# One scan and one multiplication over both channel halves in a recurrence's first chunk, and an earlier store of its first rows

### What is the reference?

```python
dA  = jnp.minimum(jnp.exp(delta[..., None] * A[None, None]), 1.0)
dBu = delta[..., None] * Bm[:, :, None, :] * u[..., None]
def step(h, inp):                          # one piece of 32 tokens
    dAk, dBuk, Ck = inp
    log_dA = jnp.log(jnp.maximum(dAk, 1e-08))
    cum    = jnp.cumsum(log_dA, axis=1)
    cum_dA = jnp.exp(jnp.minimum(cum, 20.0))
    inv    = jnp.exp(-jnp.minimum(jnp.maximum(cum, -20.0), 20.0))
    states = cum_dA * (h[:, None] + jnp.cumsum(dBuk * inv, axis=1))
    yk     = (states * Ck[:, :, None, :]).sum(-1)
    return (states[:, -1], yk)
```

### What does the change do?

In the first 16 steps scanP writes two banks (4 and 5) in one instruction of 1024 columns, and mulW works in place on both; their calls for the second half return at once. The start pattern is copied to bank 3 too, beside the one in bank 2, so that the wide scan has 1024 columns of it. scanX stays one instruction for each half and reads bank 4 or 5. From step 16 on everything is as before. SyncE issues the store of the first chunk's B and C rows ahead of fourteen weight and constant loads, where it stood behind them.

```diff
+BOTH = 16
@@ vector_program, start
                 e.tensor_copy(bank(2), starts[:, :]).then_inc(S("edge"), 1)
+                w.wait_ge(S("p_row"), 1)
+                e.tensor_copy(bank(3), starts[:, :]).then_inc(S("edge"), 1)
@@ vector_program
             def scanP(k, g):
                 w.wait_ge(S("clamp"), k + 1)
-                w.wait_ge(S("edge"), 4)
+                w.wait_ge(S("edge"), 5)
+                if k < BOTH:
+                    if g == 0:
+                        w.wait_ge(S("p_z"), 2)
+                        w.wait_ge(S("sX"), 2 * k)
+                        e.tensor_tensor_scan(out=flat(PS[:, 4:6, :]), data0=flat(PS[:, 2:4, :]), data1=flat(ab[k % 3]),
+                                             initial=0.0, op0=ALU.max, op1=ALU.mult).then_inc(S("sP"), 2)
+                    return
                 w.wait_ge(S("sX"), 2 * k + g)
@@
             def mulW(k, g):
                 w.wait_ge(S("sP"), 2 * k + g + 1)
                 w.wait_ge(S("wB"), k + 1)
+                if k < BOTH:
+                    if g == 0:
+                        wide = flat(PS[:, 4:6, :])
+                        e.scalar_tensor_tensor(out=wide, in0=wide, scalar=1.0, in1=flat(wb[k % 4]), op0=ALU.min,
+                                               op1=ALU.mult).then_inc(S("mW"), 2)
+                    return
@@ scanX
-                e.tensor_tensor_scan(out=pb[k % 2][:, g, :], data0=ab[k % 3][:, g, :], data1=bank(3),
+                e.tensor_tensor_scan(out=pb[k % 2][:, g, :], data0=ab[k % 3][:, g, :],
+                                     data1=bank(4 + g if k < BOTH else 3),
@@ sync_program, behind the expert weights and ahead of the attention weights
+            w.wait_ge(S("p_row"), 1)
+            e.dma_start(bc[0], row[0:32, :]).then_inc(S("d_bc"), 16)
             for nm_ in ("Wq", "Wk", "Wv", "out"):
                 e.dma_start(W[nm_][:, :], A[f"L1_attn_{nm_}_w"]).then_inc(S("d_att"), 16)
...
-            def start():
-                w.wait_ge(S("p_row"), 1)
-                e.dma_start(bc[0], row[0:32, :]).then_inc(S("d_bc"), 16)
```

More of the change, by code:

```diff
@@ L2607, in group_rows @@
                                 nd[G, 8 * hh:8 * hh + 8].rearrange("i k x -> k i x")).then_inc(S("d_row"), 16)
-            scan_order(IDLE | dict(start=start, prolog=prolog, rows=rows, gates=gates, ffn=ffn, kside=kside, qside=qside,
+            scan_order(IDLE | dict(prolog=prolog, rows=rows, gates=gates, ffn=ffn, kside=kside, qside=qside,
                                    turned=lambda: group_rows(0, first_n3), keys=keys))
```

### What did one profiled run look like?

One profiled execution on the slowest core, in us unless ns is written; L12 is line 12 of the kernel. 1 busy time (PEld: TensorE's weight loads), 2 busy tenths in 40 slices (PEclk: granted clock), 3 DMA queues, 4 the chain that ended last, 5 costly groups with the idle time before them and its releaser, 6 DMA issues.

```text
span 1457.6 us, 22845 instructions
## 1 busy us (share of the span) xinstructions
PE 1263.3 (87%) x8436; PEld 502.6 (34%) x8436; DVE 1223.8 (84%) x1566; ACT 1031.2 (71%) x1827; POOL 674.1 (46%) x773
## 2 busy tenths in 40 slices
PE   5555789988976996888789999999999999999996
PEld 2211334343443443333322222222222222223896
DVE  3999988898989875465899999999999999972764
ACT  5542489768846844552369998999899998998554
POOL 1889878977978775524333003000020004430374
PEclk8776889999988997999779999999999999999998
DMA  7222232223322412350232115100010000011023
GB/s 228 87 88 72 65 89 80 88 73 87 94 66 57 108 45 49 86 96 31 46 88 53 31 31 85 24 2 3 2 23 3 2 2 2 22 37 47 21 76 118
DMA packets 83609, 84.15 MB, mean 58 GB/s; under 512 B 15529, under 2 KB 59050, under 8 KB 83498
## 3 DMA queue, kind: packets, MB, share of 16 engines
q1 hardware_dynamic: 80884, 77.47, 21.0%
q0 software_dynamic: 2496, 5.13, 1.1%
q10 hardware_dynamic: 118, 0.10, 0.0%
HBM read 66.45 MB, written 16.23 MB: 57 GB/s over the span
## 4 chain that ended last, share of the span: by engine, by line
PE 50%; DVE 25%; ACT 9%; issue 8%; POOL 7%; DMA 1%; DVEq 0%; POOLq 0%; SPq 0%; ACTq 0%
DVE mx L1942 14%; PE PS L1171 13%; PE PS L1159 7%; PE PS L860 5%; PE PS L869 5%; PE PS L1123 5%; PE PS L812 3%; POOL D L2168 2%; PE PS L1241 2%; PE PS L1256 2%; DVE D L1696 1%; ACT D L1370 1%; DVE PS L1675 1%; ACT L1370 1%; PE PS L778 1%
## 5 line engine op out<-in xcount | busy, mean ns | idle before, releaser
L1557 ACT ACTIVATE aa<-PS 128x512 f32<-128x512 f32 x1024 | 552.1, 597 | 56.0 <-PE PS L1159 45.9
L1942 DVE TENSOR_REDUCE mx<-PS 128x2 f32<-128x1024 f32 x480 | 551.3, 1215 | 8.9 <-PE PS L1123 6.6
L1171 PE MATMUL PS<-aa,D 128*32 128x256 f32 x4096 | 321.3, 391 | 1.5 <-ACT aa L1557 0.6
L1159 PE MATMUL PS<-D 54*128 54x512 bf16 x1024 | 214.0, 389 | 10.2 <-ACT aa L1557 8.5
L1123 PE MATMUL PS<-D 51*128 51x512 bf16 x960 | 192.6, 386 | 11.2 <-DVE mx L1942 10.1
L2305 POOL CAST n<-nm 16x128 bf16<-16x128 f32 x15 | 4.3, 284 | 357.3 <-ACT nm L1539 357.3
L869 PE MATMUL PS<-xnT,f_w 128*128 128x512 f32 x288 | 159.1, 646 | 6.3 <-ACT HB L1397 5.6
L1675 DVE TENSOR_TENSOR_SCAN PS<-PS,D 128x512 f32<-128x512 f32 x128 | 157.5, 1231 | 7.6
L1397 ACT ACTIVATE HB<-PS 128x512 f32<-128x512 f32 x144 | 84.1, 595 | 105.4 <-PE PS L869 99.1
L1171 PEld LDWEIGHTS PS<-aa,D 128*32 128x32 f32 x4096 | 84.3, 108 | 193.4 <-issue 151.4
L860 PE MATMUL PS<-HB,f_w 128*128 128x512 f32 x288 | 145.4, 615 | 6.1 <-DVE GO L1770 5.9
(11 more groups left out here) (418 smaller groups left out, 1677.3 us busy)
## 6 DMA issues: line engine op xcount, KB each, us to landing
D<-bc SPq DMA_DIRECT2D x128, 256.0 KB, 3.6
GB<-gd SPq DMA_DIRECT2D x32, 256.0 KB, 4.3
D<-sq SPq DMA_DIRECT2D x8, 384.0 KB, 5.6
xs<-zero SPq DMA_DIRECT2D x1, 2944.0 KB, 22.2
f_w<-in_L_ffn_experts_w SPq DMA_DIRECT2D x1, 2048.0 KB, 9.1
f_w<-in_L_ffn_experts_w SPq DMA_DIRECT2D x8, 256.0 KB, 5.3
aa<-in_L_ffn_W SPq DMA_DIRECT2D x8, 256.0 KB, 3.5
D<-in_L_ffn_W SPq DMA_DIRECT2D x8, 256.0 KB, 3.7
```

The source lines that it names most:

```text
L1159: e.matmul(take_exp(s + hh), KS[64 * hh:64 * hh + 54, p, 128 * kb:128 * kb + 128], QP[64 * hh:64 * hh + 54, qc % 2, p, :], start=True, sto ...
L1171: t = e.matmul(PS[32 * j:32 * j + 32, 7, cs], va[:, kb, 9 * h:9 * h + 32], Pt[K % 3][:, 512 * j + 256 * n:512 * j + 256 * n + 256], start= ...
L1557: e.activation(Pt[K % 3][:, c:c + 512], bank((s + hh) % 3), ACT.Exp).then_inc(S("e_free"), 1)
L1942: e.tensor_reduce(mx4[:, G % 2, :, pair, b, c:c + 1], max_banks(m), AX.X, ALU.max).then_inc(freed(m)[0], 1)
```

### How long did it take before?

| what | value |
|---|---|
| median of 3 runs | 1470.61 us (1469.27 to 1471.35) |
| the profiled execution's own time | 1459.42 us |
| span of the profiled execution | 1457.6 us |
| PE busy | 1263.3 us (87%) |
| DVE busy | 1223.8 us (84%) |
| ACT busy | 1031.2 us (71%) |
| POOL busy | 674.1 us (46%) |
| scanP (L1675), both halves, all steps | 157.5 us in 128, mean 1231 ns |
| mulW (L1688), listed group | 66.8 us in 96, mean 696 ns |
| scanX (L1696), listed group | 122.6 us in 96, mean 1277 ns |

### What did the forecast say?

VectorE was taken to bound the first chunk's steps. Savings of 1.5 us (step 0), 1.1 (steps 1 to 5) and 4.1 (steps 6 to 15) sum to 6.7, so 1470.6 - 6.7 = 1463.9 us, between 1461 and 1469.5.

### What happened to the run time?

Change in run time: -0.37%.

| | before | after |
|---|---|---|
| median of 12 runs each, us | 1471.37 (1469.27 to 1475.84) | 1467.51 (1460.56 to 1472.09) |
| ratio, 95% interval | | 0.9963 (0.9947 to 0.9979) |
| the profiled execution's own time, us | 1459.42 | 1471.04 |
| its span, us, and granted clock | 1457.6, 0.934 | 1469.3, 0.925 |
| DVE instructions, busy us | 1566, 1223.8 | 1535, 1217.7 |

The account below looks back on a forecast made before the run.

Parts of the forecast that it names:

- VectorE bounds the steps, and a step falls by about 0.45 us: First chunk's late steps: VectorE fills the 6.58 us; two instructions fewer, with their gaps, bring a step to 6.13 us.
- Each of the two instructions taken out is worth the same: First chunk's 16 steps: each instruction taken out saves a fixed part estimated at 0.16 us, plus its gap.
- GpSimd nearly binds and takes 0.4 us off the 4.5 of steps 5 to 15: Steps 6 to 15: GpSimd keeps 0.09 us idle; 10 x 0.45, less about 0.4 where it binds, gives 4.1 us.
- The early store gives 1.5 us in step 0: Step 0: the B row lands in time for GpSimd's first multiplication, 1.45 us; with the wide pair counted as 1.5.
- Of 2.2 us saved in steps 1 to 5 about half is lost to the preparation of chunk 1: Steps 1 to 5: some of the 2.2 us saved only lengthens VectorE's 1.4 us wait for ScalarE; 1.1 us counted.
- The sum reaches the end: After the first chunk: nothing later depends on anything but this chain, so all 6.7 us should reach the end.
- The prediction's way to a slower end, at 1475 us: Chunk 1's preparation slips, TensorE meets the expert network at a lower clock, costing over 6.7 us; slower by over 0.2%: 0.07.

### Why was the prediction right in sum, and which of its terms were off?

The prediction was 1463.9 us, 6.7 us less than before, and the kernel became faster by 5.4 us (3.1 to 7.8) and measured 1467.5 us, inside the range of 1461 to 1469.5. The main cause of the outcome is the wide pair: in the first chunk VectorE makes the running product and its multiplication in two instructions and not four, and a late step (one of the chunk's 16, from GpSimd's multiplication by C to the next one) fell from 6.58 to 6.12 us. With the wide pair alone, the store left where it was, the ratio was 0.9971 (0.9946 to 0.9995); with the early store alone it was 0.9998 (0.9974 to 1.0022). The engine and the direction were right; that the sum fits is in part luck, as terms that were too high and too low offset each other. Point by point:

**VectorE bounds the steps, and a step falls by about 0.45 us: held, 0.46, but in part for another reason.** The prediction made up 0.45 us of two fixed parts of 0.16 and of the gaps that go with them. The fixed parts came out: twice 1.23 us became 2.30 and twice 0.70 became 1.23, which is 0.16 and 0.17. The gaps did not: they take 0.26 us of a step where they took 0.28, as the wide multiplication starts 0.09 us behind the wide scan where a narrow one started 0.04 behind a narrow one. The rest, 0.11 us, came from where the prediction had nothing: the two recurrences, whose instructions stayed narrow, took 1.22 us each and now take 2.33 together. So the 0.46 is 0.16 + 0.17 + 0.11 + 0.02, and its nearness to 0.45 is luck. The groups of the 32 recurrences show it, before and in the changed kernel:

```profile
L1696 DVE TENSOR_TENSOR_SCAN D<-D,PS 128x512 f32<-128x512 f32 x32 | 39.0, 1218 | 0.9
```

```profile
L1713 DVE TENSOR_TENSOR_SCAN D<-D,PS 128x512 f32<-128x512 f32 x32 | 37.4, 1207 | 0.4
L1682 DVE TENSOR_TENSOR_SCAN PS<-PS,D 128x1024 f32<-128x1024 f32 x16 | 36.8, 2298 | 2.1
```

The busy time fell from 39.0 to 37.4 us, though only the bank that these instructions read was changed (the last row is that of the wide scans). With the scan wide and the multiplication narrow, so that a multiplication stands between the two recurrences, it was 39.0 again. So what counts besides the number of instructions is which of them stand back to back without waiting on each other. The durations of the multiplication, a scalar_tensor_tensor with one input in PSUM, agree with the Trainium skill, "VectorE: DVE Perf Modes", section "The TRN2 errata": it states (N + 151)/0.96 ns for an fp32 tensor_tensor addition of N columns, by which 512 take an estimated 0.69 us and 1024 take 1.22, where the traces have 0.70 and 1.23.

**Each of the two instructions taken out is worth the same: failed.** The prediction priced both the same, 0.16 us and a gap. With the scan alone wide the step was 6.27 us: the scan brought 0.31, and the multiplication, made wide after it, 0.15. With both scans done ahead, the second multiplication no longer has to wait for a scan behind the first recurrence, and the gaps of a step fell to 0.16 us; the wide multiplication raised them to 0.26 again. The other order, the multiplication wide first, was not run, so the split holds for this order only.

**GpSimd nearly binds and takes 0.4 us off the 4.5 of steps 5 to 15: it did bind, and nearly all came back; 4.53 us were saved, not 4.1.** GpSimd was said to have 0.09 us left; steps in which it ran without a wait took 5.98 us against 6.12, so it had 0.14. In the two steps in which it has one more multiplication (1.26 us) for chunk 1, it set the pace: each took 7.21 us and saved 0.27, which is 0.38 less than twice 0.46. But VectorE ran ahead meanwhile, and steps behind them saved more than 0.46 us, up to 0.60 in one that took 5.98.

**The early store gives 1.5 us in step 0: too high, it gave 0.98.** This is the time from the start of VectorE's product at the end of the start stage to step 0's multiplication by C, 10.61 us before and 9.63 in the changed kernel. The first multiplication of GpSimd did start right behind its input product (0.15 us after it; before, it waited 1.45 us). But it then ran 2.65 us and not 2.34: VectorE's clamp of the decays in SBUF (37.63 to 38.32 us) was running when it started, at 37.87. In the kernel whose store was put back it started after that clamp and took 2.34 again. The Trainium skill, "SBUF — State Buffer", section "Who interferes with whom", says that the two engines share a port pair, that an instruction of VectorE in a 2-port mode, which tensor_scalar can enter, contends with GpSimd for it, and that whoever issues first holds it for the whole instruction while the other is blocked. The clamp is a tensor_scalar that had 0.45 us left, and GpSimd took 0.31 us longer, so the trace agrees in kind and not in size, and no run took the clamp away. The wide pair had no part in the 0.98 us: with the store alone the stretch was the same 9.63 us.

**Of 2.2 us saved in steps 1 to 5 about half is lost to the preparation of chunk 1: right in kind, larger in size.** The changed kernel kept 0.57 us, where the prediction had 1.1. VectorE's wait for ScalarE grew from 1.4 to 3.4 us, as ScalarE's work there hangs on TensorE's convolution of chunk 1, which takes no fewer matmuls for the steps being shorter. With three quarters of that convolution left out the wait was gone and steps 0 to 5 took 30.73 us instead of 34.22. What the prediction did not have is that the convolution itself took longer. Its first half, in the timelines of TensorE before and after:

```profile
49.99 5.12 PE L778 MATMUL PS<-xnT,D 128*128 128x512 f32 x8 [0.69 <-ACT xnT L1320]
```

```profile
49.85 6.15 PE L780 MATMUL PS<-xnT,D 128*128 128x512 f32 x8 [0.69 <-ACT xnT L1322]
```

Against VectorE's product at the end of the start stage it began 15.27 us behind in the first (49.99 - 34.72) and 13.42 in the second (49.85 - 36.43), so 1.85 us sooner, and then took 1.03 us more. TensorE had been idle ahead of this work, and its granted clock was 0.50 (1.2 GHz) until between 52 and 53 us before and until between 54 and 55 us in the changed kernel, then 1.00 (2.4 GHz): about 18 us behind the product in both. The same microsecond in the two traces, before and changed (the granted clock is the third number from the end):

```profile
53.00:54.00 1.00, 1.00 (x3) 0.38 (x2) 0.93 (x3) 0.00 (x0) 1.00 (x1) 1.00 0.02 8
```

```profile
53.00:54.00 1.00, 1.00 (x2) 0.33 (x1) 0.64 (x1) 0.00 (x0) 1.00 (x1) 0.50 0.00 0
```

So the convolution that began sooner did more of its work at the lower level. In the six traces that have the whole convolution it took, by its start behind the product, 5.12 us at 15.27, 5.23 at 14.44 (wide pair alone), 5.60 at 14.30 (store alone), 5.66 at 13.63 (wide scan, narrow multiplication), 6.15 at 13.42 (changed) and 5.93 at 13.38 (recurrence wide too). These are single traces, and how much of it is the chance of an execution is not shown.

It also accounts for why the two parts of the change don't add up. The steps pull the preparation of chunk 1 forward with them: with the store on top of the wide pair it began 1.02 us sooner (13.42 for 14.44), and 0.92 of that went into eight matmuls that took 6.15 us for 5.23; what was left at step 15 is 0.1 us. With the store alone it began 0.97 us sooner and took 0.48 us longer (5.60 for 5.12), and 0.46 us were left.

**The sum reaches the end: supported, not shown to the microsecond.** The traces have 6.1 us saved at step 15, and the timed difference is 5.4 (3.1 to 7.8). The prediction had it that nothing later depends on anything but this chain; the traces don't bear that out, as what comes behind varies with TensorE's granted clock, by 4.3 us in one stretch alone. The row of each kernel for the stretch from step 32's multiplication by C to step 47's (window, us, busy us and instructions of PE, PEld, DVE, ACT and POOL, then the granted clock, the share of the DMA engines and GB/s), before, changed, and with the multiplication narrow:

```profile
287.41:408.11 120.70, 108.98 (x269) 47.66 (x268) 110.03 (x136) 93.38 (x127) 100.72 (x75) 0.97 0.31 84
```

```profile
284.46:409.47 125.01, 112.67 (x267) 48.44 (x266) 110.41 (x136) 93.55 (x127) 100.63 (x74) 0.93 0.29 81
```

```profile
283.25:404.28 121.03, 109.37 (x269) 47.74 (x269) 110.03 (x136) 93.77 (x127) 100.63 (x74) 0.97 0.30 83
```

The changed kernel lost 4.3 us there in this execution, at a clock of 0.93 for 0.97, and TensorE's busy time is 3.7 us longer. With the wide scan in place but the clock at 0.97 the stretch took 121.03 us, and the same in both traces of the kernel with the short convolution (121.04 and 121.06, at 0.97), which has the whole wide pair. So it goes with the clock and not with the wide instructions. Whether a shorter first chunk makes the lower clock more frequent there is open: of the six traces with the wide scan three had the longer stretch (124.8 to 125.0 us at 0.93), and with the store alone it was 123.06 us at 0.94; no run was made to tell this from chance. Its price, if any, is in the timed 5.4 us. The kernel with the short convolution had 9.6 us saved at step 15 and was timed at 7.6 us less (4.1 to 11.2), which fits a gain that arrives whole and one that loses a part. The prediction's way to a slower end, at 1475 us, named such a loss; if it is there, it was not enough to turn the result.

### What carries over to other kernels?

Count a VectorE instruction that goes away with its fixed part, and look apart from that at what depended on it: here the merged scan was worth 0.31 us a step, of which 0.16 was its own shorter duration, and merging two recurrences that didn't wait on each other was worth nothing. Before an engine is made faster, find the other chain that it meets next, and look at the clock at which that chain will run when it starts sooner: here it began 1.85 us sooner and lost 1.03 of it at the lower level, and two changes ahead of the meeting point did not add. When a gain of a few microseconds is looked for in executions that differ by 12, measure it stage by stage in the traces and leave only the arrival at the end to the timed runs.

### What did the runs show of the hardware that was not expected?

- Two independent scans of 512 columns, one right behind the other, took 2.33 us together; two that each waited for the result of a multiplication ahead of them took 1.22 us each, and started 0.03 us behind it. One scan of 1024 columns took 2.29 to 2.30.
- The changed kernel's twelve runs go from 1460.56 us at a mean granted clock of 0.932 to 1472.09 at 0.922, with the same program and data; the three shortest have a clock of 0.931 or 0.932, the others 0.921 to 0.928.
- Even the first 14 us differ. The windows from 10 to 14 us, before and after, on the same instructions of the same input:

```profile
10.00:14.00 4.00, 3.83 (x9) 1.81 (x10) 0.00 (x0) 1.58 (x4) 1.20 (x2) 1.00 0.99 305
```

```profile
10.00:14.00 4.00, 3.81 (x5) 1.64 (x6) 0.00 (x0) 1.52 (x3) 1.20 (x2) 0.57 0.99 311
```

  TensorE had run the same matmuls in the same order up to there, and was granted 1.00 in one and 0.57 in the other; the end of the start stage moved by 1.71 us with it (VectorE's product at 34.72 and 36.43 us). It is not the change that does this: the two traces of the kernel with the short convolution, one program, have 0.64 and 1.00 in that window and the product at 36.52 and 34.79 us, and of all eight traces the four with 1.00 have it at 34.6 to 34.8 us and the other four at 36.2 to 36.5. That is why the stages above are measured from that product and not from the start of the span.
